# A down-projection weight read from a transposed copy in memory, with the weights prepared in another order

### What does this kernel compute?

```python
def _weight_quant(w):
    scale = 1.0 / jnp.clip(jnp.mean(jnp.abs(w)), 1e-05)
    return jnp.clip(jnp.round(w * scale), -1.0, 1.0) / scale
def _act_quant(x):
    scale = 127.0 / jnp.clip(jnp.max(jnp.abs(x), axis=-1, keepdims=True), 1e-05)
    return jnp.clip(jnp.round(x * scale), -128.0, 127.0) / scale
def _bitlinear(x, w):
    return jnp.einsum('bsi,oi->bso', _act_quant(x), _weight_quant(w))
def _L0_ffn_ref(x, w_gate, w_up, w_down):   # w_gate, w_up: (4096, 1024); w_down: (1024, 4096)
    gate = jax.nn.silu(_bitlinear(x, w_gate))
    return _bitlinear(gate * _bitlinear(x, w_up), w_down)

x = x + 0.5 * _L0_ffn_ref(_layernorm(x), w_gate, w_up, w_down)
x = x + _L0_attn_ref(_layernorm(x), ...)    # w, u, mix_k, mix_v, mix_r, Wk, Wv, Wr, Wo
x = x + 0.5 * _L0_ffn_ref(_layernorm(x), w_gate, w_up, w_down)
```

### What does the change do?

The weights are prepared in the order down, gate, up instead of gate, up, down, and the down weight gets a transposed copy in memory like the other two; `down` reads its `dslab` from that copy by a plain load in place of a transposing one. The copies go through three `trow` buffers instead of two. To make room for the third, the scratch output of the absolute sum is halved, and each sum is taken in two halves.

```diff
--- before.py
+++ after.py
@@ -212,21 +212,21 @@
         ibat = [sbt0(f"ibat{i}", [P, BELEM], I8) for i in range(2)]
         bbat = [sbt0(f"bbat{i}", [P, BELEM], BF16) for i in range(2)]
         mbat = [sbt0(f"mbat{i}", [P, BELEM]) for i in range(2)]
-        obat = sbt0("obat", [P, BELEM])
+        obat = sbt0("obat", [P, BELEM // 2])
         acc = sbt0("acc", [P, 1])
-        red = sbt0("red", [P, 24])
+        red = sbt0("red", [P, 48])
         rowbuf = sbt0("rowbuf", [1, P])
         sca = sbt0("sca", [1, 2])
-        trow = [sbt0(f"trow{i}", [P, WMAX], BF16) for i in range(2)]
+        trow = [sbt0(f"trow{i}", [P, WMAX], BF16) for i in range(3)]
         qg = DmaQ(nc, ctx, "qg", nc.sync, k=4)
         qm = DmaQ(nc, ctx, "qm", nc.scalar, k=4)
         ALLQ.extend([qg, qm])
         scr_red = nc.dram_tensor("scr_red", [P], F32, kind="Internal").ap()
         scr_sca = nc.dram_tensor("scr_sca", [2], F32, kind="Internal").ap()
 
-        wlist = [(0, wg_in, scr_g, scr_gT, II, C, True),
-                 (1, wu_in, scr_u, scr_uT, II, C, True),
-                 (2, wd_in, scr_d, scr_dT, C, II, False)]
+        wlist = [(2, wd_in, scr_d, scr_dT, C, II, True),
+                 (0, wg_in, scr_g, scr_gT, II, C, True),
+                 (1, wu_in, scr_u, scr_uT, II, C, True)]
         def nbat(RR, CC2):
             BW_ = min(BELEM // CC2, RR // P)
             return RR // P // BW_
@@ -247,10 +247,13 @@
             tok = qm.put(ap2(mbat[b], 0, BN),
                          win[nb * BW_ * P:(nb + 1) * BW_ * P, :])
             qm.wait(S, tok)
-            S.wait(S)
-            S.inc(nc.scalar.activation(
-                ap2(obat, 0, BN), ap2(mbat[b], 0, BN), ACT.Abs,
-                accum_out=red[:, 8 * oi + nb:8 * oi + nb + 1]))
+            BH = BN // 2
+            for h in range(2):
+                S.wait(S)
+                S.inc(nc.scalar.activation(
+                    ap2(obat, 0, BH), ap2(mbat[b], h * BH, BH), ACT.Abs,
+                    accum_out=red[:, 16 * oi + 2 * nb + h:
+                                  16 * oi + 2 * nb + h + 1]))
             sd[nb] = S.c
             mb_guard[b] = S.c
 
@@ -259,7 +262,8 @@
             V.wait(S, mean_sdone[oi][NB - 1])
             if sc_prev["t1"] is not None:
                 qso.wait(V, sc_prev["t1"])
-            V.inc(nc.vector.tensor_reduce(acc[:], red[:, 8 * oi:8 * oi + NB],
+            V.inc(nc.vector.tensor_reduce(acc[:],
+                                          red[:, 16 * oi:16 * oi + 2 * NB],
                                           AXX, ALU.add))
             V.wait(V)
             nc.scalar.wait_ge(V.sem, V.c)
@@ -293,11 +297,11 @@
             qm.wait(V, t4)
             qm.wait(S, t4)
 
-        prev_tr = [None, None]
+        prev_tr = [None, None, None]
         relayout_pend = []
 
         def relayout_block(scr_nat, scr_T, RR, cb):
-            b = cb % 2
+            b = cb % 3
             if prev_tr[b] is not None:
                 qst.wait(nc.sync, prev_tr[b])
             tok = qtr.put(ap2(trow[b], 0, RR),
@@ -637,8 +641,7 @@
                         nc.sync.wait_ge(TE.sem, dn_war[ic - 2])
                     thq = qtr.put(hqT[hb][:], shq[:, ic * P:(ic + 1) * P],
                                   transpose=True)
-                    tds = qtern.put(dslab[hb][:], scr_d[:, ic * P:(ic + 1) * P],
-                                    transpose=True)
+                    tds = qtern.put(dslab[hb][:], scr_dT[ic * P:(ic + 1) * P, :])
                     qtr.wait(TE, thq)
                     qtern.wait(TE, tds)
                     if ic == 0:
```

### What did one profiled run look like?

The page is one execution under the profiler, slowest core; times in us unless marked ns, Lnnn a source line. Parts: engine busy times, 40 slices in busy tenths (PEclk is TensorE's granted clock), DMA queues, the critical chain, the costliest instruction groups (busy, mean ns, idle before and its releaser), DMA issues.

```text
span 8982.7 us, 50233 instructions; the slowest of 8 cores (8804.4 to 8982.7 us)
## 1 busy us (share of the span) xinstructions
PE 3636.2 (40%) x15872; PEld 1603.0 (18%) x15872; DVE 2655.6 (30%) x2719; ACT 1353.7 (15%) x1964; POOL 665.7 (7%) x540
## 2 busy tenths in 40 slices
PE   0000545343363535343463535442464435442463
PEld 0000212131121212131121212231121212231121
DVE  1212122374302132274302132275302132275302
ACT  1211201031110201021110201021110101021110
POOL 0000101000010101000110101000110101000110
PEclk9999978766797878766797868766787878766797
DMA  7799242501234242501243332501243332501243
GB/s 191 201 173 201 84 103 86 102 1 56 83 105 112 85 103 82 106 1 56 78 110 94 103 88 91 112 1 47 84 113 75 122 88 91 112 1 47 83 114 94
DMA packets 1440635, 825.52 MB, mean 92 GB/s; under 512 B 1138041, under 2 KB 1400188, under 8 KB 1420668
## 3 DMA queue, kind: packets, MB, share of 16 engines
q1 hardware_dynamic: 1403920, 612.58, 29.6%
q10 hardware_dynamic: 29676, 167.79, 5.2%
q0 software_dynamic: 6784, 41.94, 1.9%
HBM read 402.68 MB, written 159.39 MB: 63 GB/s over the span
## 4 chain that ended last, share of the span: by engine, by line
PE 31%; DVE 23%; DMA 21%; SPq 9%; ACT 9%; issue 5%; another core or an unknown queue 1%; DVEq 0%; ACTq 0%; POOL 0%; POOLq 0%
PE psA L548 11%; DMA dslab<-scr_d 10%; PE psA L555 10%; SPq L60 8%; PE psA L651 7%; DVE s2v L589 3%; ACT gate_w L564 3%; DMA scr_hq<-hqb 3%; ACT u_w L567 3%; PE psA L815 2%; DVE hqi L617 2%; DVE hqb L620 2%; DMA uslab<-scr_uT 1%; DVE xkb L788 1%
## 5 line engine op out<-in xcount | busy, mean ns | idle before, releaser
L651 PE MATMUL psA<-dslab,hqT 128*128 128x512 bf16 x4096 | 1168.7, 442 | 2055.2 <-DMA dslab<-scr_d 2054.8
L548 PE MATMUL psA<-gslab,xqT 128*128 128x512 bf16 x4096 | 998.1, 388 | 2127.3 <-DMA uslab<-scr_uT 1495.6
L573 POOL TENSOR_TENSOR hbuf<-gate_w,u_w 128x512 f16<-128x512 f32 x512 | 648.3, 1266 | 6679.5 <-ACT u_w L567 6679.5
L555 PE MATMUL psA<-uslab,xqT 128*128 128x512 bf16 x4096 | 973.0, 381 | 0.0
L651 PEld LDWEIGHTS psA<-dslab,hqT 128*128 128x128 bf16 x4096 | 420.0, 109 | 2803.1 <-issue 2536.4
L548 PEld LDWEIGHTS psA<-gslab,xqT 128*128 128x128 bf16 x4096 | 378.2, 99 | 2722.9 <-issue 2346.8
L663 DVE SCALAR_TENSOR_TENSOR xres<-psA,dsc,xres 128x1024 f32<-128x1024 f32 x64 | 77.7, 1277 | 2100.3 <-PE psA L651 2100.3
L589 DVE TENSOR_REDUCE s2v<-hbuf 128x4 f32<-128x16384 f16 x16 | 275.5, 17216 | 1283.2 <-POOL hbuf L573 1283.2
L564 ACT ACTIVATE gate_w<-psA,gsc 128x512 f32<-128x512 f32 x512 | 351.9, 687 | 1753.6 <-PE psA L555 1753.4
L555 PEld LDWEIGHTS psA<-uslab,xqT 128*128 128x128 bf16 x4096 | 403.2, 98 | 492.2 <-issue 16.1
L414 DVE TENSOR_SCALAR lnv<-lnv 128x4 f32<-128x4 f32 x24 | 4.1, 170 | 1397.5 <-ACT xqb L404 1397.5
(11 more groups left out here) (208 smaller groups left out, 3102.3 us busy)
## 6 DMA issues: line engine op xcount, KB each, us to landing
gslab<-scr_gT SPq DMA_DIRECT2D x128, 1024.0 KB, 5.5
uslab<-scr_uT SPq DMA_DIRECT2D x128, 1024.0 KB, 8.0
scr_hq<-hqb ACTq DMA_DIRECT2D x64, 1024.0 KB, 3.9
xres<-x SPq DMA_DIRECT2D x4, 4096.0 KB, 13.8
wbat<-Wg SPq DMA_DIRECT2D x8, 2048.0 KB, 27.2
mbat<-Wg ACTq DMA_DIRECT2D x8, 2048.0 KB, 10.7
mbat<-Wu ACTq DMA_DIRECT2D x8, 2048.0 KB, 10.2
wbat<-Wu SPq DMA_DIRECT2D x8, 2048.0 KB, 20.0
```

Source lines behind the costliest of these rows:

```text
L548: inst = nc.tensor.matmul(psum(bk_g, IW), ap2(xqT[alt], ct * TTILE + sub * P, P), ap2(gslab[sb_], ct * IW, IW), start=(ct == 0), stop=(ct ...
L555: inst = nc.tensor.matmul(psum(bk_u, IW), ap2(xqT[alt], ct * TTILE + sub * P, P), ap2(uslab[sb_], ct * IW, IW), start=(ct == 0), stop=(ct ...
L573: G.inc(nc.gpsimd.tensor_mul(ap2(hbuf, sub * II + iw * IW, IW), gate_w[sb_][:], u_w[sb_][:]))
L651: inst = nc.tensor.matmul(psum(sub * NCW + cw, CW), ap2(hqT[hb], sub * P, P), ap2(dslab[hb], cw * CW, CW), start=(ic == 0), stop=(ic == NI ...
```

### How long did it take before?

| | before |
|---|---|
| median of 3 runs | 8989.4 us (8986.41 to 9003.54) |
| the profiled execution's own time | 8984.32 us |
| its span on the slowest core | 8982.7 us (cores: 8804.4 to 8982.7) |
| PE (TensorE matmul) busy | 3636.2 us (40%) |
| DVE (VectorE) busy | 2655.6 us (30%) |
| ACT (ScalarE) busy | 1353.7 us (15%) |
| POOL (GpSimd) busy | 665.7 us (7%) |

### What was predicted before the run?

The prediction took TensorE in the down projection to be bound by a round trip through two buffer pairs, ended by dslab's landing. 8989 - 333 (plain load) + 112 (prologue) = 8768, so 8770 us; range 8580 to 8970 us.

### Faster or slower?

The edit saved 1.7% of the run time.

The changed kernel took 8837.73 us (median of 10 runs, 8797.47 to 8939.02) beside 8987.52 us for the kernel before; the ratio is 0.9834 with a 95% interval of 0.9813 to 0.9856, so about 149 us (0.0166 of 8987.5) came off. The 8939.02 us come from an execution in which half of the chip's cores ran longer at a lower clock, and the ratio leaves it out. In the profiled executions the span of the slowest core went from 8982.7 to 8812.8 us.

The account below looks back on a forecast made before the run.

Parts of the forecast that it names:

- two terms: Down stages: plain load saves about 333 us; prologue: last weight's copy running alone adds 112 us.
- What bounds the down stage: Down projection: TensorE bound by a round trip through two buffer pairs, ended by dslab's landing; about 256 trips.
- What the plain load saves: Down stage: dslab's plain load lands in 2.1 us, not 3.4; 1.3 us saved per round trip, about 333 us.
- More can't be had by much: Down stage: little saving beyond about 333 us, since hqT's own transpose comes behind dslab's load.
- The prologue: Before the first layer: the up weight's eight transposes run alone, 14.06 us each, adding 112 us.
- The way to the other side: Down stage: plain load, sharing the transposes' queue, lands no sooner; only the tail is left, 9100 us; slower 0.14.

### Why was the prediction right, with two terms off that partly made up for each other?

The main cause of the 149 us is the plain load of the down weight, which gives about 207 us; the longer prologue takes about 58 us of that back. The changed kernel with only the transposing load put back took 1.0064 times the time of the kernel before, which measures the 58 us; the 207 us are its distance to the 0.9834 of the whole change, taken over two sets of runs (some 175 to 240 us). These are figures of the slowest core. On the mean of the eight cores the down stages gave 174 us and the prologue took 56. An odd-numbered core was the slowest in 12 of the 13 runs of the kernel before beside which the experiments were timed, and in the profiles the odd cores gained 216 us in the down stages where the even ones gained 132. The prediction had nothing on this difference between cores.

**What bounds the down stage: right.** The prediction said that in the down projection a round trip of two pairs of buffers, ended by the landing of the weight's slab (256 KB), sets the pace, two steps of 128 channels at a time and 256 times in all. After the change the wait still ends with the weight slab. Issuing that load ahead of the activations' transposing load brought the ratio from 0.9834 to 0.9588, and leaving it out after the second step of each stage to 0.9361.

**What the plain load saves: the term that was mis-sized.** The prediction took 2.1 us for the landing of 256 KB, from 1 MB that landed in 5.5 us, and so 1.3 us saved per round trip, 333 us. It landed in 2.9 us at the median and, on the slowest core, never under 2.6. The step that failed is the guess of 2.1 us, nearer to a quarter of 5.5 us than to the transposing load's 3.4: a quarter of the bytes took more than half of the 5.5 us. The transposing load had landed in 3.4 us, so 0.5 us was there to gain. On the mean of the eight cores the down stages, by VectorE's wait for their results, shrank by 174 us (2040.7 to 1866.6), 55 of them matmul time; the other 119 us are 0.47 us on each of 256 round trips. In the later runs, two kernels with and without the transposing load (they differ besides in the prologue's order alone) were 198 us apart in that wait (2081.6 and 1883.9), 79 of them matmul time, and again 0.46 us a trip for the rest.

The Trainium skill's page "DMA: Bandwidth & Descriptors", section "Anatomy of one DMA — SWDGE (gpsimd) path", states about 2.0 us of fixed cost plus the bytes over 436 GB/s, fitted on GpSimd's path; for 262144 bytes that makes an estimate of 2.6 us. The trace, where SyncE issues the load, agrees at its minimum of 2.6 us and lies above at its median of 2.9; for the 1 MB load the same fit makes an estimate of 4.4 us, and that landed in 5.5 us.

**"More can't be had by much", because the activations' transposing load would be the next to set the pace: wrong.** That load is issued 1.2 us ahead and lands in 2.7 us, while the weight's slab lands 1.2 + 2.9 = 4.1 us after that issue, so 1.4 us lay between the two. With the weight's load left out after two steps, another 1.23 us per round trip went on the mean core, beside 76 us of matmul time.

**The clock: left out.** The prediction left the matmuls as they were. Over the 16 stages the same matmuls were busy 55 us less on the mean core, 1074.5 us instead of 1129.2; between the two kernels of the later runs it was 79 us, and with the weight load left out a further 76 us. The granted clock (as a share of full speed) goes with it: in the first down stage on the slowest core it stood at 0.67 to 0.84 in eight of thirteen stretches of 10 us before, where waits of 2 to 4.3 us parted the matmuls (3.75, 1.98 and 4.33 in the first three round trips) and eight matmuls took up to 3.6 us; after the change it stood at 1.00 for 70 us on end and eight took 1.9 us, most of them behind waits of 0.8 to 1.7 us. The kernel before has such waits too for some trips, 1.4 to 1.5 us, and 1.00 there. The length of a single wait does not settle it: behind a wait of 2.75 us eight matmuls took 3.56 us in the kernel before, and behind one of 2.78 us sixteen took 3.61 us in the changed kernel. That the matmul time lies on the path is read from one stage: there the matmuls were busy 13 us less (78.25 to 65.06), and their part of the chain fell by 12, from 45 us (33.3% of 135) to 33 us (26.7% of 124). No run changed the clock alone, so the split between wait and clock is read from traces and was not isolated.

The Trainium skill's page "TensorE: Matmul & The Clock Gate", section "What's actually happening", says that the clock has two levels and that recent activity of TensorE chooses between them; the trace agrees, with groups of eight matmuls that take 3.3 to 3.6 us at the one level and 1.9 us at the other.

**The prologue: right in kind, too dear.** It forecast 112 us for the last weight's copy, eight transposes of 14.06 us that run alone at the end. That price was read where the transposes ran beside another weight's loads and stores, and was near the lowest of the eight there (13.9 to 45.9 us); alone they took 4.6 to 8.2 us of issue each, and all eight with their stores 66 us. The whole prologue cost 56 us more than before on the mean core and, by the run with the transposing load put back, 0.64% of the time, about 58 us. Part of that small cost is the order: with the down weight last again, the kernel took 0.9896 times the time of before, about 56 us more than in the order chosen.

The sum thus came out as 8987.5 - 207 + 58 = 8838 us instead of 8989 - 333 + 112 = 8768 us: both terms were about one and a half to two times too large, with opposite signs. That the sum came within 70 us is in part luck: with the gain alone put right it would have been 8894 us. The time lies below that of the kernel before, clear of the noise, as the prediction had it with 0.80; but it is less than 2% below, and whoever counts only 2% as faster has to call it the same, to which it gave 0.06. The way to the other side, a plain load that lands no sooner, did not happen; the run that has just that, the prologue's cost without the gain, came to 1.0064 of the time before, about 9045 us and not 9100. Not tried: the third row buffer and the halved sums by themselves.

### What carries over to other kernels?

Before counting on a smaller or simpler transfer, find the shortest landing of any DMA of that size in the trace: here no load or transpose of the down stage landed in under 2.3 us in any of the traces, with 128 KB or with 256, and at the median the plain load gained half a microsecond on the transposing one (2.9 us and 3.4). In a loop that a round trip of loads sets, look at which load is issued last and how long the issue ahead of it holds the queue: putting the load with the shorter issue first gained more here (ratio 0.9834 to 0.9588) than the whole change. Price work by rows from the same company: a transpose for the up weight's copy held the queue 16.6 us at the median beside other loads and 7.3 us alone.

### What did the runs show of the hardware that was not expected?

Taking away the weight's load altogether did not make the transposing loads beside it any faster: by core, their median landing was 2.6 to 2.9 us with a transposing neighbour, 2.7 to 2.8 with a plain one and 2.6 to 2.7 with none. Put behind a plain load, it was 2.9 to 3.0 us.

The granted clock in one stage of one kernel took both of its levels, and it went with how the idle time was cut up, though not by a rule that these rows show. In the first down stage of the kernel before, the stretches with waits of 3.75, 1.98 and 4.33 us ran at 0.67 to 0.83 and one with waits of 1.4 to 1.5 us at 1.00; in the changed kernel waits of 0.8 to 1.7 us ran at 1.00, but so did two of 2.78 us.

The kernel before treated the cores unevenly: its four odd cores waited 2084 to 2100 us in the down stages and its even ones 1971 to 2005, with matmuls busy 1158 to 1169 us on the odd cores and 1078 to 1106 on the even ones, while after the change all eight waits lie between 1840 and 1910 us. With the transposing load put back alone the odd cores again waited longest (2125 to 2155 us beside 1988 to 2101), so the unevenness came with that load; why the odd cores was not looked into.
